# Attention: keys per head pair, laid out by DMA; next batch's rows transposed by DMA; engines' order changed

### What is the reference?

```python
def _L1_xattn_ref(hidden_q, kv_c, Wq, w_kc_q, w_kc_kv, W_qr, W_kr, Wo):
    H, K, D_C, D_CQ, R = (16, 128, 128, 384, 64)
    ...
    q_hk = (hidden_q @ Wq.T).reshape(b, s, H, K)
    q_big = jnp.einsum('bshk,hkq->bshq', q_hk, w_kc_q)
    kv_rope = kv_c * cos[None] + _rotate_half(kv_c) * sin[None]
    q_r = jnp.einsum('bshq,hqr->bhsr', q_big, W_qr)
    k_r = jnp.einsum('bld,hdr->bhlr', kv_rope, W_kr)
    scores = jnp.einsum('bhsr,bhlr->bhsl', q_r, k_r)
    attn = jax.nn.softmax(scores, axis=-1)
    ctx_c = jnp.einsum('bhsl,bld->bhsd', attn, kv_rope)
    ctx_lat = jnp.einsum('bhsd,hkd->bshk', ctx_c, w_kc_kv)
    return ctx_lat.reshape(b, s, H * K) @ Wo.T

x = x + _L0_xattn_ref(ctx_512, _layernorm(x), ...)   # adjacency
x = x + _L0_ffn_ref(_layernorm(x), ...)              # 8 experts, top 2, and a shared FFN
x = x + _L1_xattn_ref(_layernorm(x), ctx_512, ...)   # this stage
x = x + _L1_ffn_ref(_layernorm(x), ...)
```

### What was edited?

Keys are made for two heads at a time, with each head's weights once (wkr holds half as much). High and low parts of a pair's keys and queries go to the tiles k_pair and q_pair, from which SyncE copies them by DMA into four tiles KK and four tiles Q, four copies for the keys and four for the queries of a pair. The queries' twelve matmuls are in two halves, in steps 1 and 2. The next batch's normed rows are split into fp16 parts by ScalarE and GpSimd and transposed by a DMA; the gathered rows have one pair of buffers, whose first also holds the normed rows. ScalarE's exponential comes behind the step's other work, and VectorE's low parts and the last additions of a batch are in other steps.

```diff
-        self.wkr = sc.sb("wkr", [P, H, 2, 2 * R], FP16)
+        self.wkr = sc.sb("wkr", [P, H // 2, 2, 2 * R], FP16)
...
                         after(pool, s_phi, 3 * n + 3)
                         nc.gpsimd.tensor_tensor(st_q[pp][:, :, 1, e, :], c_q[:, :, :], st_q[pp][:, :, 0, e, :], ALU.subtract)
                         nc.gpsimd.tensor_tensor(st_v[pp][:, e, 1, :], c_vo[:, :], st_v[pp][:, e, 0, :], ALU.subtract)
-                        for two in range(2):
-                            last = nc.gpsimd.tensor_tensor(st_k[pp][:, e, 1, two, :], c_kr[:, :],
-                                                           st_k[pp][:, e, 0, two, :], ALU.subtract)
-                        last.then_inc(s_plo, 1)
+                        nc.gpsimd.tensor_tensor(st_k[pp][:, 1, e, :], c_kr[:, :], st_k[pp][:, 0, e, :],
+                                                ALU.subtract).then_inc(s_plo, 1)
                     for u in range(2):
                         n = 4 * i + 2 * par + u
                         pool.wait_ge(s_tab, 32 * i + 32)
                     after(a, s_wst[pp], 48 * b)
                     nc.scalar.activation(st_q[pp][:, :, 0, e, :], c_q[:, :, :], ACT.Copy).then_inc(s_phi, 1)
                     nc.scalar.activation(st_v[pp][:, e, 0, :], c_vo[:, :], ACT.Copy).then_inc(s_phi, 1)
-                    nc.scalar.activation(st_k[pp][:, e, 0, :, :], c_kr[:, :].unsqueeze(1).to_broadcast([P, 2, R]),
-                                         ACT.Copy).then_inc(s_phi, 1)
+                    nc.scalar.activation(st_k[pp][:, 0, e, :], c_kr[:, :], ACT.Copy).then_inc(s_phi, 1)
                 if more:
...
     NH = H * B
+    NP = NH // 2
     with ExitStack() as ctx:
         sc = Scope(nc, ctx)
         Q = [sc.sb(f"Q{i}", [P, S], FP16) for i in range(4)]
-        KH = [sc.sb(f"KH{i}", [P, S], FP16) for i in range(2)]
-        KL = [sc.sb(f"KL{i}", [P, S], FP16) for i in range(2)]
+        KK = [sc.sb(f"KK{i}", [P, 2, S], FP16) for i in range(4)]
+        kt, qt = sc.sb("k_pair", [P, 2, S], FP16), sc.sb("q_pair", [P, 2, S], FP16)
...
-             "probs_hi", "probs", "ctx", "ctx_hi", "ctx_lo", "out", "acc"))
-        s_T = [sc.sem(f"at_probs_transposed{i}") for i in range(2 * NT)]
-
-        y = [[sc.sb(f"at_y{n}_{c}", [P, D]) for c in range(2)] for n in range(2)]
-        xn = sc.sb("at_xn", [P, D])
+             "probs_hi", "probs", "ctx", "ctx_hi", "ctx_lo", "out", "acc", "k_laid_out", "q_laid_out"))
+        s_T = [sc.sem(f"at_probs_transposed{i}") for i in range(2)]
+
+        y = [sc.sb(f"at_y{c}", [P, D]) for c in range(2)]
+        xn = y[0]
+        xrow = sc.sb("at_xrow", [P, KD, 2, P], FP16)
         xst, xmv, xstd, xrstd = (sc.sb("at_x" + n, shape) for n, shape in (
             ("stats", [P, NT, 6]), ("meanvar", [P, NT, 2]), ("std", [P, NT]), ("rstd", [P, NT])))
-        s_y = [sc.sem(f"at_y_loaded{n}") for n in range(2)]
+        s_y = sc.sem("at_y_loaded")
...
+            n = (at[1] - 5) // 2
+            return n, NT * at[0] + n
 
...
 
         @block.sync
         def _(sp):
+            def lay_keys(p):
+                sp.wait_ge(s_klo, p + 1)
...
+                    for half in range(2):
+                        sp.dma_start(KK[(2 * p + e) % 4][half * R:(half + 1) * R, :, :],
+                                     kt[e * R:(e + 1) * R, :, :]).then_inc(s_KK, 16)
+
+            def lay_queries(p):
+                sp.wait_ge(s_qlo, p + 1)
+                upto(sp, s_S, NT * (2 * p - 2))
+                for e in range(2):
+                    for hl in range(2):
+                        sp.dma_start(Q[(2 * p + e) % 4][hl * R:(hl + 1) * R, :],
+                                     qt[e * R:(e + 1) * R, hl, :]).then_inc(s_QQ, 16)
+
+            lay_keys(0)
+            lay_queries(0)
+            lay_keys(1)
             for G in range(NH):
                 for t in range(NT):
                     slot = G % 2 * NT + t
+                    if t == 3 and G % 2 and (G + 3) // 2 < NP:
+                        lay_keys((G + 3) // 2)
+                    if t == 3 and G % 2 == 0 and real(G + 2):
+                        lay_queries((G + 2) // 2)
                     sp.wait_ge(s_pn, NT * G + t + 1)
                     if t == 0:
                         upto(sp, s_ctx, G - 2)
                     sp.dma_start_transpose(pT[G % 3][:, :, :, t * P:(t + 1) * P].rearrange("p h l s -> p (h l) s"),
-                                           pn[slot][:, :, :].rearrange("p h l -> p (h l)")).then_inc(s_T[slot], 16)
+                                           pn[slot][:, :, :].rearrange("p h l -> p (h l)")).then_inc(s_T[G % 2], 16)
+                    if t == 0 and (at := coming(G, NORMED)):
+                        n, m = row(at)
+                        sp.wait_ge(s_xlo, m + 1)
+                        sp.dma_start_transpose(
+                            keep.xT[:, at[0] + 1, :, :, n * P:(n + 1) * P].rearrange("p k l s -> p (k l) s"),
+                            xrow[:, :, :, :].rearrange("p k l s -> p (k l s)")).then_inc(s_xT, 16)
 
         @block.gpsimd
         def _(pool):
-            for n in range((B - 1) * NT):
-                if n >= 2:
-                    pool.wait_ge(s_add, n - 1)
+            def gather(n):
+                upto(pool, s_add, n)
                 for c in range(2):
-                    nc.gpsimd.indirect_dma_start(y[n % 2][c][:, :], None, scratch.ys[:, :],
+                    nc.gpsimd.indirect_dma_start(y[c][:, :], None, scratch.ys[:, :],
                                                  bass.IndirectOffsetOnAxis(keep.place[:, c, NT + n:NT + n + 1], 0)
-                                                 ).then_inc(s_y[n % 2], 16)
+                                                 ).then_inc(s_y, 16)
+
+            gather(0)
+            for b in range(B - 1):
+                if b > 0:
+                    pool.wait_ge(s_xlo, NT * b)
+                    gather(NT * b)
+                for n in range(1, NT):
+                    gather(NT * b + n)
+                for n in range(NT):
+                    pool.wait_ge(s_xhi, NT * b + n + 1)
+                    nc.gpsimd.tensor_tensor(xrow[:, :, 1, :], xn[:, :].rearrange("p (k t) -> p k t", k=KD),
+                                            xrow[:, :, 0, :], ALU.subtract).then_inc(s_xlo, 1)
 
...
+            def queries(p, part, parts):
+                b, h = 2 * p // H, 2 * p % H
+                w = lambda hl, c: keep.wqc[:, h // 2, c, hl, :]
+                x = lambda hl, c: keep.xT[:, b, c, hl, :]
+                all_mm = [(w(i, c), x(j, c)) for c in range(KD) for i, j in ((0, 0), (0, 1), (1, 0))]
+                n = len(all_mm) // parts
+                for i in range(part * n, part * n + n):
+                    last = nc.tensor.matmul(psQK[:, :], *all_mm[i], start=i == 0, stop=i == len(all_mm) - 1)
+                if part == parts - 1:
+                    last.then_inc(s_qps, 1)
+
+            def keys(p):
+                b, h = 2 * p // H, 2 * p % H
+                split_matmuls(nc, psQK[:, :], [(lambda hl: keep.wkr[:, h // 2, hl, :],
                                                 lambda hl: keep.kvs[:, b, hl, :])]).then_inc(s_kps, 1)
 
             def context(G, half):
                 nc.tensor.matmul(psO[t][:, :], cs(0), ws(1), start=False, stop=False)
                 nc.tensor.matmul(psO[t][:, :], cs(1), ws(0), start=False, stop=h == H - 1).then_inc(s_out, 1)
 
-            queries(0)
+            keys(0)
+            pe.wait_ge(s_klo, 1)
+            queries(0, 0, 1)
             pe.wait_ge(s_qlo, 1)
-            keys(0)
+            keys(1)
             for G in STEPS:
                 if G == H - 3:
                     pe.wait_ge(s_kvs, 32 * (B - 1))
                 for st in range(NT):
                     jj = NT * G + st
                     if real(G):
-                        if st == 0:
-                            pe.wait_ge(s_klo, G + 1)
-                            pe.wait_ge(s_qlo, G // 2 + 1)
+                        if st == 0 and G % 2 == 0:
+                            pe.wait_ge(s_KK, 64 * (G // 2 + 1))
+                            pe.wait_ge(s_QQ, 64 * (G // 2 + 1))
                         upto(pe, s_exp, jj - 1)
                         q = Q[G % 4][:, st * P:(st + 1) * P]
-                        nc.tensor.matmul(psS[st % 2][:, :], q, KH[G % 2][:, :], start=True, stop=False)
-                        nc.tensor.matmul(psS[st % 2][:, :], q, KL[G % 2][:, :], start=False, stop=True).then_inc(s_S, 1)
+                        nc.tensor.matmul(psS[st % 2][:, :], q, KK[G % 4][:, 0, :], start=True, stop=False)
+                        nc.tensor.matmul(psS[st % 2][:, :], q, KK[G % 4][:, 1, :], start=False, stop=True).then_inc(s_S, 1)
                     if st == 0 and real(G - 3):
                         context(G - 3, 1).then_inc(s_ctx, 1)
-                    if st == 1 and real(G + 1):
-                        if G % 2:
-                            pe.wait_ge(s_qlo, (G + 1) // 2 + 1)
```

(203 more changed lines are left out.)

16 lines of the change are left out of this document (5 added, 11 removed).

### What did one profiled run look like?

How to read it: one execution, slowest core, us unless ns; L and a number is a source line. 1 busy time by engine, 2 the same in 40 slices (tenths; PEclk the granted TensorE clock), 3 DMA queues, 4 the chain that set the end, 5 groups by cost and what they waited for, 6 DMA issues and landing times. The chain is left out here.

```text
span 2054.9 us, 24989 instructions
## 1 busy us (share of the span) xinstructions
PE 1702.4 (83%) x8116; PEld 832.9 (41%) x8117; DVE 1190.7 (58%) x2419; ACT 781.9 (38%) x1507; POOL 164.0 (8%) x208
## 2 busy tenths in 40 slices
PE   5355439996789994588889888988878999999999
PEld 3233424443356663133333333333334444444444
DVE  6889864434532223577787787777767433333332
ACT  3323341002433332477666667766653111111100
POOL 3233434000000001100010000000000000000000
PEclk7666559998789997799999999999999999999999
DMA  7345344002732223855565565565551100100001
GB/s 243 126 156 184 125 155 181 1 1 92 234 130 82 82 82 118 240 108 103 108 126 101 100 116 98 100 105 99 107 144 52 42 21 21 42 1 1 1 21 62
DMA packets 339075, 200.70 MB, mean 98 GB/s; under 512 B 285216, under 2 KB 295712, under 8 KB 337440
## 3 DMA queue, kind: packets, MB, share of 16 engines
q1 hardware_dynamic: 328544, 170.07, 32.8%
q0 software_dynamic: 6720, 22.03, 3.2%
q10 hardware_dynamic: 3712, 7.34, 1.0%
HBM read 89.54 MB, written 42.73 MB: 64 GB/s over the span
## 5 line engine op out<-in xcount | busy, mean ns | idle before, releaser
L1200 ACT ACTIVATE f_silu<-f_psG 128x512 f32<-128x512 f32 x88 | 52.5, 597 | 551.6 <-PE f_psU L155 551.6
L1611 ACT ACTIVATE p<-psS,nmx 128x512 f32<-128x512 f32 x256 | 175.6, 686 | 185.6 <-DVE nmx L1662 184.7
L1249 DVE SCALAR_TENSOR_TENSOR f_silu<-f_psU,f_silu 128x512 f32<-128x512 f32 x88 | 60.8, 691 | 308.3 <-ACT f_silu L1200 308.3
L1662 DVE TENSOR_REDUCE nmx<-psS 128x1 f32<-128x512 f32 x256 | 174.0, 680 | 39.2 <-PE psS L1528 38.2
L1648 DVE SCALAR_TENSOR_TENSOR pn<-p,rinv,pn 128x512 f16<-128x512 f32 x256 | 190.5, 744 | 8.5 <-ACT pn L1582 7.5
L1582 ACT ACTIVATE pn<-p,rinv 128x512 f16<-128x512 f32 x256 | 181.4, 709 | 0.0
L154 PE MATMUL f_psD<-f_w,f_hT 128*128 128x512 f16 x352 | 133.5, 379 | 0.0
L153 PE MATMUL f_psD<-f_w,f_hT 128*128 128x512 f16 x352 | 133.5, 379 | 0.0
L155 PE MATMUL f_psD<-f_w,f_hT 128*128 128x512 f16 x352 | 133.5, 379 | 0.0
L1234 DVE SCALAR_TENSOR_TENSOR x<-f_psD,x 128x512 f32<-128x512 f32 x96 | 65.1, 689 | 97.3 <-PE f_psD L155 97.3
L1527 PE MATMUL psS<-KH,Q 128*128 128x512 f16 x256 | 98.6, 385 | 16.2 <-ACT p L1611 8.3
(11 more groups left out here) (296 smaller groups left out, 3572.9 us busy)
## 6 DMA issues: line engine op xcount, KB each, us to landing
e_raw<-in_w_e SPq DMA_DIRECT2D x24, 768.0 KB, 4.8
f_raw<-in_w SPq DMA_DIRECT2D x12, 1024.0 KB, 4.9
expert_inputs<-zeros SPq DMA_DIRECT2D x8, 1280.0 KB, 8.0
e_x<-expert_inputs SPq DMA_DIRECT2D x39, 256.0 KB, 2.7
expert_outputs<-e_y SPq DMA_DIRECT2D x39, 256.0 KB, 2.0
f_raw<-in_w_s SPq DMA_DIRECT2D x6, 768.0 KB, 6.7
x<-in_x SPq DMA_DIRECT2D x4, 1024.0 KB, 9.3
r_wq<-in_wq SPq DMA_DIRECT2D x16, 256.0 KB, 2.7
```

The lines of the kernel that those rows point to most:

```text
L1611: nc.scalar.activation(p32[st][:, :], psS[st % 2][:, :], ACT.Exp, bias=nmx[:, st:st + 1], accum_out=rsum[:, st:st + 1]).then_inc(s_exp, 1)
L1662: nc.vector.tensor_reduce(nmx[:, st:st + 1], psS[st % 2][:, :], AX.X, ALU.max, negate=True).then_inc(s_max, 1)
```

### How fast was the old version?

| what | before |
| --- | --- |
| median of 3 runs | 2059.86 us (2059.18 to 2062.5) |
| the profiled execution: its own time, its span | 2056.5 us, 2054.9 us |
| mean granted TensorE clock over the span | 0.916 |
| busy over the span: TensorE, VectorE, ScalarE | 1702.4, 1190.7, 781.9 us |
| 1200 to 1300 us (attention): busy TensorE, VectorE, ScalarE | 84.77, 80.79, 68.61 us |
| the same: mean share of the DMA engines, granted clock | 0.55, 1.00 |
| 1600 to 2055 us (last FFN, 455 us): TensorE busy, matmuls | 450.90 us, 2096 |
| first matmul of the first queries | 822.04 us |

### Faster or slower?

Faster: a run takes 2.7% less time than it did.

The changed kernel takes 2004.99 us (median of 4 runs, 2003.56 to 2010.83) against 2061.07 us, a ratio of 0.9732 (0.9718 to 0.9746): 55 us or 2.7% faster. The profiled execution has a span of 2003.1 us against 2054.9 us.

What follows compares the result with a forecast made beforehand. TensorE bounds the attention stage, with idle time mostly waiting for psQK: 0.32 + 0.15 + 1.0 - 0.2 = 1.27 us a head, times 64 is 81 us, less 8 us: 73 us, so about 1985 us (1945 to 2030 us).

Steps and rivals of the forecast that it cites:

- Waits for psQK, 1.0 us a head: Attention stage: TensorE waits 27.7 us in 300 us for VectorE to empty psQK; nearly all 1.0 us a head should go.
- the 1.27 us a head that were forecast: Attention stage: sum of the gains a head, 0.32 + 0.15 + 1.0 - 0.2 us, times 64 is 81 us.
- 1.5 matmuls a head fewer, 0.32 us: TensorE in the attention stage: the change takes 1.5 matmuls a head away, a gain of 0.32 us a head.
- The transposes, 0.15 us a head: TensorE in the attention stage: the change takes the transposes away, a gain of about 0.15 us a head.
- Queries landing late, 0.2 us a head: SyncE's queue: a pair's query copies may be late behind transposes, a loss of 0.2 us a head.
- The rival that copies and transposes in one queue would hold each other up (2110 us): SyncE's queue: every pair waits some 4 us more than it saves, 32 times, about 2110 us; chance of slower 0.09.
- Gathers and start, 8 us: Single gather buffer pair holds VectorE about 1 us in three heads a batch; start copies about 5 us once; 8 us lost.

### Why the forecast held, and which of its terms did not

The forecast was 1985 us (1945 to 2030 us), 73 us faster than before; measured were 2004.99 us, 55 us faster. That TensorE is held up by psQK, the one PSUM tile for queries, keys and the next batch's transposes, was right: between 1100 and 1400 us it stood idle for 37.1 us before, and 30.1 us of that were waits for ScalarE and VectorE to empty psQK; after, it stood idle for 24.0 us, with 2.6 us of them for psQK. The 18 us that are missing are mostly one wait that the forecast did not have, and its other terms missed both ways and in part made up for each other. The figures of single waits and of the clock come from one profiled execution of each kernel.

**The main cause.** psQK is turned over less often: for each pair of heads it is filled, split and freed twice and not three times, and that one turn is worth 21 us. A turn is three or more matmuls into psQK, the eviction of the high part by ScalarE and that of the low part by VectorE. 44 of the 55 us are there without the new order of work: with the places of psQK's work, the exponentials and the low parts all put back, the kernel took 0.9786 of the time before (2017.03 us), against 0.9732 for the whole change. What stays changed in that run is above all that a pair of heads uses psQK twice and not three times, and that its queries are emptied by one instruction of 128 rows on each engine (ScalarE 594 ns, VectorE 683 ns) where there were two of 64 rows (ScalarE 590 and 592 ns, VectorE 684 and 693 ns); the layout by DMA, the rows' transposes by DMA, the single pair of gather buffers and the later additions stay too. On that kernel, with the rows transposed on TensorE, a second key turn for each pair, three matmuls and two evictions into a spare tile, cost 21 us (2034.38 against 2011.18 us; ratios 0.9869 and 0.9769). So the turn saved is 21 us there, three matmuls included, and this is shown by a run. The run with the second turn has as many matmuls of 512 columns in a head as the kernel before and is still 27 us faster. The trace puts these 27 us down mostly to the queries' shorter turn: TensorE's wait for their low part was 16.0 us in 300 us before, 0.56 us a head, and 6.2 us or 0.21 us a head in the run with the second turn, over 64 heads some 23 us by my estimate. That part was not tried alone, and the copies by DMA into four tiles and the later additions at the end of a batch changed with it; it stays argued, not shown. The Trainium skill, in "PSUM — Partial Sum Buffer", section "The four PSUM rules", states that one matmul's output is at most one bank, 512 columns of fp32; the query and key matmuls write psQK 512 columns wide in every row here, so by that rule two of them can't share it side by side, and the rows show them taking turns.

**Waits for psQK, 1.0 us a head, all gone: right for psQK, wrong for the sum.** The forecast took 27.7 us in 300 us away (it left out the 2.4 us ahead of the rows' transposes) and put nothing in their place. They went down to 2.6 us. But TensorE's wait for psC, the PSUM tile that the context matmuls fill, rose from 2.3 to 21.1 us in the same 300 us, 0.6 us for each of the 31.8 heads in it. The change moves VectorE's eviction of the context's low part from step 1 to step 2 of a head's four, just ahead of the matmuls that need psC again. This is the term that failed: the diff shows the move and the forecast doesn't speak of it. With that eviction back in step 1 and nothing else changed no such wait is left among the longest, and the kernel took 1984.05 us, 17 us less. The step is not all of it: with every order put back the eviction is in step 1 too, and TensorE still waited 11.0 us for psC in 300 us. It is luck that those 1984.05 us are all but exactly the 1985 us of the forecast, as the terms below show. In part it is luck too that the stretch without gathers gained the 1.27 us a head that were forecast (9.1 us a head against 10.4 us): beside the 1.0 us won on psQK stand the 0.6 us lost on psC.

**1.5 matmuls a head fewer, 0.32 us: counted in full, worth a third.** With the three key matmuls of each pair made twice, 96 more of them at 0.215 us, the kernel was 7 us slower (about 1 to 13 us by the two intervals) and not 21 us. Most of what a matmul more or less takes turns up in TensorE's idle time, where it waits for someone.

**The transposes, 0.15 us a head: nothing that shows.** With the old orders, putting the next batch's transposes back on TensorE, in place of GpSimd's split and the DMA, made no difference (ratios 0.9769 and 0.9786, intervals that overlap).

**Queries landing late, 0.2 us a head: not so in the kernel as changed.** Between 860 and 1450 us TensorE's matmuls waited once for them, 2.2 us, though the DMA share was 0.88. With the context's eviction back in step 1 these waits were 8.9 us between 860 and 1440 us, so a faster stage does meet them. The rival that copies and transposes in one queue would hold each other up (2110 us) did not occur. Its price does not follow from its words either: 4 us more than is saved, 32 times, are 128 us over the kernel before, about 2188 us; near 2110 us one comes only by taking the 73 us of the forecast off again. What can go wrong is the tile at the other end: in a run where ScalarE had to write the pair's tile again before its copies had landed, the kernel took 2146.75 us.

**Gathers and start, 8 us: about twice that.** VectorE waited 10.7 us for gathered rows between 860 and 1450 us in six waits, and behind the two longest, 3.67 and 3.54 us, TensorE went 5.60 and 5.12 us without a matmul. Two pairs of gather buffers and a tile of their own for the normed rows, in a kernel that leaves out the projection weights of heads 13 to 15, gave 8 us back. The time from the stage's first matmul to its first maximum rose from 22.2 us (822.04 to 844.2 us) to 29.0 us (819.46 to 848.5 us), 7 us; TensorE's wait of 5.20 us for the keys' copies there is new. The Trainium skill, in "DMA: Bandwidth & Descriptors", section "Issuing engines are not separate DMA queues", says that DMAs started by any engine end up on the same 16 DMA engines and interleave there; the trace agrees: between 1000 and 1060 us, where both run, the gathers that GpSimd starts land in 6.1 us, against 4.2 us before, and the queries' copies that SyncE starts in 4.6 us, against 2.0 us between 1100 and 1400 us, where the gathers land in 4.4 us.

**TensorE's clock: not in the forecast.** The granted clock between 860 and 1450 us was 1.00 before and is 0.97 after. Behind the wait of 5.60 us it is seen at the lower of its two levels, 1.2 GHz of 2.4, matmuls 0.43 us apart in place of 0.215 us. If TensorE's pace were all that counted, 0.03 of 590 us would be 18 us, which I call an upper estimate. With two pairs of gather buffers, and with the context's eviction in step 1, the clock was 0.99, so some of the 8 us and of the 17 us that these runs gave back may be clock; no run separates it.

**The new order as a whole** brings 11 us (0.9786 to 0.9732), less than its best part. The exponential last on ScalarE and the low parts one step earlier cost 10 us (with both put back, and SyncE's copies one transpose earlier, the kernel took 1996.13 us), and the context's eviction in step 2 costs 17 us. psQK's old places put back alone, in the new order of ScalarE and VectorE, cost 44 us (2047.67 us), and there it is ScalarE that waits 40.2 us in 300 us for the queries' matmuls, with the exponentials behind it. With the exponentials and low parts in their old order, the old places of psQK's work and of the context's eviction together cost 21 us (1996.13 to 2017.03 us; ratios 0.9684 and 0.9786); the places alone were not tried there.

### What carries over to other kernels?

A PSUM tile that several steps use in turn costs its whole chain, matmul, high part, low part, each time, so count the turns and the instructions of a turn before the matmuls. For each eviction that a diff moves, look which matmul reuses its tile next: 27.7 us of waits went away on one tile and 18.8 us came back on the neighbour's. A wait that is put down to one instruction may have begun further ahead in that engine's order: 5.60 us of wait for VectorE's eviction began with its 3.67 us of wait for a gathered row. A piece of an order should be put back both alone and with the rest: the places of psQK's work alone were worth 44 us here, and all of the order together 11 us.

### What did the runs show of the hardware?

- Copies of 128 KB and of 64 KB within SBUF, issued between transposes on the same queue, landed in 2.5 and 2.0 us (medians between 1100 and 1400 us), and at a DMA share of 0.88 in place of 0.57 the transposes' landing rose only from 3.1 to 3.3 us.
- GpSimd's subtraction of 128x512 fp32 into fp16 took 1.16 us, against 0.68 us for the same on VectorE out of PSUM.
- TensorE's granted clock was 1.00 in every stretch of 60 us from 880 to 1480 us before; in the kernel after it was 0.91 between 1000 and 1060 us, where TensorE stood still for 5.60 and 5.12 us, its matmuls then starting 0.43 us apart in place of 0.215 us, and 0.97 between 1180 and 1240 us, where it stood still for 3.12 us.
- Evictions of 64 and of 128 rows of 512 columns out of PSUM took the same time: ScalarE 590 and 594 ns, VectorE 684 and 683 ns.
